# Two transfers of the value weights moved ahead of x6 and x7 in SyncE's queue

### What is the reference?

```python
h = tok(x, W, b)                           # patch embedding: 768 -> 256
h = h + attn(layernorm(h))                 # 16 heads of 64; relu(v); softmax over the top 10% of scores
h = h + ffn(layernorm(h))                  # gated recurrence over the 64 images, then tanh
# attn: q, k, v = split(x @ W_qkv.T)       # W_v is 1024 x 256: the value weights, in_v_w
# step: f, i = sigmoid(..); g = tanh(..); c = f * c + i * g
```

### What does the change do?

`v0` and `v1` (512 KB each) are issued ahead of `x6` and `x7` (384 KB each) instead of behind them. They wait for nothing; x6 waits for the split of x2, x7 for that of x3. All engines' lists of work stay as they are.

```diff
-LOADS = ("x0 tok0 tok1 x1 x2 tokb x3 x4 x5 x6 x7 v0 v1 q0 q1 x8 x9 k0 own0 k1 own1 out0 own2 x10 x11 out1 own3 x12 "
+LOADS = ("x0 tok0 tok1 x1 x2 tokb x3 x4 x5 v0 v1 x6 x7 q0 q1 x8 x9 k0 own0 k1 own1 out0 own2 x10 x11 out1 own3 x12 "
```

### What does the profiler show before the change?

The page is one execution under the profiler, slowest core; times in us unless marked ns, Lnnn a source line. Parts: engine busy times, 40 slices in busy tenths (PEclk is TensorE's granted clock), DMA queues, the critical chain, the costliest instruction groups (busy, mean ns, idle before and its releaser), DMA issues.

```text
span 316.8 us, 13862 instructions; the slowest of 8 cores (311.0 to 316.8 us)
## 1 busy us (share of the span) xinstructions
PE 301.2 (95%) x5670; PEld 235.5 (74%) x5670; DVE 242.9 (77%) x850; ACT 185.4 (59%) x424; POOL 141.6 (45%) x285
## 2 busy tenths in 40 slices
PE   6796999999999999999999999999999999999775
PEld 4684767777778877777797788796777787778763
DVE  5647978997977848888849698899798768898434
ACT  4538878896457737648557458656564755452111
POOL 0085973673765774735755343541653222200000
PEclk9988888899889999999999999999999999999755
DMA  6999993100511132100006000010000000000002
GB/s 166 259 232 354 316 291 120 57 2 4 152 40 72 53 103 56 57 4 5 4 4 204 5 6 5 7 52 4 4 3 6 4 4 5 2 4 2 5 2 68
DMA packets 8579, 21.75 MB, mean 69 GB/s; under 512 B 1474, under 2 KB 2626, under 8 KB 8516
## 3 DMA queue, kind: packets, MB, share of 16 engines
q1 hardware_dynamic: 8372, 20.73, 22.1%
q10 hardware_dynamic: 144, 0.13, 0.1%
HBM read 19.80 MB, written 0.52 MB: 64 GB/s over the span
## 4 chain that ended last, share of the span: by engine, by line
PE 84%; DVE 6%; DMA 6%; ACT 1%; SPq 1%; issue 1%; POOL 0%; DVEq 0%
PE p_v L602 9%; PE p_v L606 9%; PE p_v L605 9%; PE p_embed L602 6%; PE p_embed L606 5%; PE p_embed L605 5%; PE p_gates L814 5%; PE p_gates L832 5%; PE p_wide L673 4%; DMA xf<-in_x 3%; PE p_attn L721 3%; DMA stage<-in_v_w 3%; PE p_wide L602 2%; PE p_wide L606 2%; PE p_wide L605 2%; PE p_turn L635 2%
## 5 line engine op out<-in xcount | busy, mean ns | idle before, releaser
L538 POOL TENSOR_TENSOR xs_lo<-xf,xs_hi 128x256 f16<-128x256 f32 x81 | 57.8, 734 | 18.3 <-ACT xs_hi L910 18.3
L602 PE MATMUL p_v<-vw_hi,zt_hi 128*128 128x512 f16 x128 | 49.7, 389 | 2.5 <-DVE vw_lo L1022 2.5
L606 PE MATMUL p_v<-vw_hi,zt_lo 128*128 128x512 f16 x128 | 49.6, 388 | 0.0
L605 PE MATMUL p_v<-vw_lo,zt_hi 128*128 128x512 f16 x128 | 49.6, 388 | 0.0
L602 PE MATMUL p_embed<-tokw_hi,xs_hi 128*128 128x256 f16 x168 | 47.3, 282 | 1.5 <-DVE tokw_lo L1022 1.5
L606 PE MATMUL p_embed<-tokw_hi,xs_lo 128*128 128x256 f16 x168 | 47.4, 282 | 0.0
L605 PE MATMUL p_embed<-tokw_lo,xs_hi 128*128 128x256 f16 x168 | 47.3, 282 | 0.0
L928 ACT ACTIVATE vn_hi<-p_v 128x512 f16<-128x512 f32 x64 | 37.7, 594 | 16.3 <-PE p_v L606 15.9
L1022 DVE SCALAR_TENSOR_TENSOR vn_lo<-p_v,vn_hi 128x512 f16<-128x512 f32 x64 | 43.5, 682 | 2.1 <-ACT vn_hi L928 1.5
L910 ACT ACTIVATE xs_hi<-xf 128x768 f16<-128x768 f32 x32 | 26.7, 838 | 12.0 <-DMA xf<-in_x 5.3
L997 ACT ACTIVATE gt<-pre 128x48 f32<-128x48 f32 x54 | 13.0, 241 | 34.6 <-DVE pre L1161 34.4
(11 more groups left out here) (197 smaller groups left out, 1013.2 us busy)
## 6 DMA issues: line engine op xcount, KB each, us to landing
xf<-in_x SPq DMA_DIRECT2D x32, 384.0 KB, 4.9
stage<-in_v_w SPq DMA_DIRECT2D x2, 512.0 KB, 8.6
stage<-in_q_w SPq DMA_DIRECT2D x2, 512.0 KB, 11.2
stage<-in_k_w SPq DMA_DIRECT2D x2, 512.0 KB, 10.9
hown<-h SPq DMA_DIRECT2D x64, 8.0 KB
stage<-in_out_w SPq DMA_DIRECT2D x2, 512.0 KB, 8.4
stage<-in_ffn_w SPq DMA_DIRECT2D x2, 512.0 KB, 7.8
stage<-in_rec_w SPq DMA_DIRECT2D x2, 512.0 KB, 6.0
```

Source lines behind the costliest of these rows:

```text
L538: low = pool.tensor_tensor(xs[1][:, p % XS, cut], xf[:, p % XB, cut], xs[0][:, p % XS, cut], ALU.subtract)
L602: first = pe.matmul(o, sh, mh, start=start, stop=False, skip_group_check=skip)
L605: pe.matmul(o, sh, ml, start=False, stop=False, skip_group_check=skip)
L606: return pe.matmul(o, sl, mh, start=False, stop=stop, skip_group_check=skip)
```

### How long did it take before?

| | before |
|---|---|
| device time, median of 3 | 316.92 us |
| the profiled execution: time, span | 318.37 us, 316.8 us |
| spans of the 8 cores | 311.0 to 316.8 us |
| TensorE busy (matmul) | 301.2 us, 95% |
| VectorE, ScalarE, GpSimd busy | 242.9, 185.4, 141.6 us |
| DMA, whole span | 21.75 MB, mean 69 GB/s |
| median time from issue to landing: x, v weights, q weights | 4.9, 8.6, 11.2 us |

### What was expected?

The prediction took the cores to be bound by arrival around the change. The stage loses about 1.3 us, later waits absorb a quarter, so 316.9 + 1.0 = 317.9 us, range 316.2 to 319.4.

### Did it help?

Change in run time: +0.72%.

| | before | after |
|---|---|---|
| device time, median | 317.05 us (316.89, 316.92, 317.18 and 347.2) | 319.61 us (319.39 to 319.82, 4 runs) |
| ratio, 95% interval | | 1.0072 (1.0049 to 1.0095) |
| the profiled execution: time, span | 318.37, 316.8 us | 319.39, 317.8 us |
| spans of the 8 cores | 311.0 to 316.8 us | 313.7 to 317.8 us |
| TensorE busy | 301.2 us, 95% | 299.5 us, 94% |

The account below looks back on a forecast made before the run.

Parts of the forecast that it names:

- the wait for the value weights set the pace around 28 us: Before the first value product at 28.63 us: TensorE idles 2.48 us, ending a chain through the value weights' landing.
- x6 would be ready at about 22.5 us, by 1.05 MB at 237 GB/s: DMA queue: 1.05 MB moved ahead of x6 need 4.4 us, so x6, split from 18.68 us before, slips.
- this delay passes by turn 0: ScalarE's order: split 6 stands ahead of normal 0, z is ready 1.83 us after its start, turn 0 at 24.5.
- turn 0 and embeds 5 and 6 take some 5.2 us after it: TensorE after turn 0: embeds 5 and 6 take 5.2 us, first value product at about 29.9 us instead of 28.63.
- later waits absorb a quarter: After the first value product: of about 1.3 us lost in the stage, later waits should absorb a quarter.
- The other side that was named, x6 slipping by only 2 us: DMA serves transfers side by side, embeds fill the wait, value product at 28.1 us; about 316.2 us; faster by over 0.2%: 0.16.

### Why was the prediction right on the side and short on the size?

The steps named here are split 6 (ScalarE makes the hi part of x6, the input of image pair 6), normal 0 (ScalarE writes z, the normalized pair 0), turn 0 (TensorE transposes z), embeds 5 and 6 (TensorE's products on x5 and x6) and the value products of pair 0 (TensorE, with the value weights v0 and v1).

The kernel got slower because x6 landed later behind the two value weights (its split started at a mean of 23.4 us instead of 18.5), TensorE then stood 3.2 to 6.2 us with nothing to do, and its clock was at one half for the embeds that followed. With the weights moved ahead of x7 alone, x6 staying first, the ratio was 0.996 (0.993 to 0.999); with the whole change and matmuls on zeros in the wait, which kept the clock at 1.00, the loss in mean core span fell from 1.6 to 0.6 us. The measured ratio of the change is 1.0072 (1.0049 to 1.0095), 2.3 us; 1.0 us was forecast. By the ratio the kernel takes 319.2 us, near the upper end of the range (319.4); the median of its four times, 319.61 us, is above it.

- **That the wait for the value weights set the pace around 28 us.** Right. Before, TensorE idled 2.48 us on the slowest core (0.8 to 3.25 us on the 8) before the first value product. With the weights ahead of x7 alone the kernel gained 0.4%.
- **That x6 would be ready at about 22.5 us, by 1.05 MB at 237 GB/s.** The mechanism held, and the size came within a microsecond on average: split 6 started at 22.3 to 24.6 us, mean 23.4. Its own sum, 18.68 and 4.4, gives 23.1; the 22.5 took 0.6 us off that without a reason, and turn 0 came at a mean of 25.2 us where 24.5 was forecast.
- **That this delay passes by turn 0 (the transposes of pair 0), which waits in ScalarE's list behind split 6.** Right for this kernel: the idle time before turn 0 was 4.98 us and its releaser was z. But it was not the only road. With normal 0 put ahead of split 6, turn 0 went out at 19.77 us on the slowest core and TensorE waited 4.12 us for the lo part of x6 before embed 6 instead; the ratio was still 1.0042 (1.0022 to 1.0062).
- **That turn 0 and embeds 5 and 6 take some 5.2 us after it.** This term was mis-sized, and it is the step that failed. From turn 0 to the first value product core 2 took 7.56 us (25.48 to 33.04), and the 8 cores 6.1 to 7.6 us. In the kernel before it was 5.4 us on the slowest core (20.73 us to the end of embed 6 at 26.15); the forecast of 29.9 us fits that and not its own 24.5 and 5.2, which make 29.7. The 5.2 us were read from a stretch in which TensorE had been busy without a break, at a granted clock of 0.81; behind the wait it was 0.53 on core 2 from 24 to 30 us. So the first value product came at a mean of 32.0 us instead of 28.0: 4.1 us were lost at this point, where 1.3 was forecast. On another chip core 2 took 7.1 us with the change, and 4.4 us when 30 matmuls on zeros filled most of the wait, at a clock of 1.00. The mean core span fell from 312.9 to 311.8 us by it, with 311.25 us for the kernel before.
- **That later waits absorb a quarter.** The share was 40% on core 2, and nothing on core 1 (first value product 4.4 us later, span 4.7 us longer). On core 2 it came with something that was not forecast. The first value product came 3.8 us later (29.22 to 33.04), but the read of pair 1's first value product only 1.9 us (37.89 to 39.76). The kernel before had its own half clock behind its wait, 0.57 from 30 to 34 us where the changed kernel had 0.72. Its span grew by 2.3 us. That 1.0 us and 2.3 us lie no further apart is in part luck: a loss three times the forecast at the first value product met a larger absorption, and the slowest core before belonged to the die whose cores had shown 0.91 to 0.92 from 70 to 100 us, where the changed kernel showed 1.00.

The Trainium skill, "TensorE: Matmul & The Clock Gate", section "What's actually happening", says that a clock gate sets TensorE's rate by how busy it has been lately, so that idling, not heavy use, brings the half rate. The trace agrees: 0.50 after a wait of 4.98 us, and 1.00 in the same place with the wait filled. The other side that was named, x6 slipping by only 2 us, did not come about: split 6 started 4.8 us later. A slip of that size was seen with one value weight ahead of x6 instead of two: its split started at 19.9 to 21.5 us, and no loss was seen in the few runs.

What stays open: how the 2.3 us divide on the first chip, where cores 0 to 3 grew by 3.6 us in the mean and cores 4 to 7 shrank by 1.0. On the chip where it was tried, the change cost 1.6 us of mean core span, of which about 1.1 (standard error 0.3) went with the filled wait; on another chip, with 26 matmuls instead of 30, 1.3 us above the kernel before remained.

### What carries over to other kernels?

A load moved ahead in a queue that is already full pushes the next one back, here by about its own bytes over the rate of that stretch (1.05 MB at 237 GB/s are 4.4 us, and 4.8 us were measured); look at who waits for the one that is pushed, on every engine, before you count what the one that is pulled gains. Move it only past a transfer that has slack: past x7 alone it gained 0.4%, past x6 as well it lost 0.7% (on another chip). When a change makes a wait of several microseconds on TensorE, price the work behind it at half clock too, not only at the rate that the same instructions showed in a busy stretch. And compare core by core: a difference between two slowest cores can hide that they lie on different dies at different clocks.

### What did the runs show of the hardware?

Waits did not all have the same effect. The granted clock fell to one half behind all waits of the change (3.2 to 6.2 us on 8 cores) and behind 4.12 us (ScalarE's normal 0 moved ahead of split 6); it stayed at 1.00 behind waits of 1.63, 1.76 and 1.55 us. In between it came out both ways: one half behind 1.87 and 2.70 us on two cores of the kernel before, 2.43 us (26 matmuls in the wait) and 2.75 us (one value weight ahead of x6); no fall behind 2.48 us in the kernel before, 2.84 us (normal 0 first), and 2.70 and 2.86 us (one value weight ahead). (Ahead of its waits the kernel before stood at 0.81, the kernels of the experiments at 1.00.) So the length of a wait does not decide it by itself. Matmuls on zeros, whose results nobody used, held the clock at 1.00 through 3.44 us of the wait. A 128x256 matmul of embed 5 showed 0.42 us at the half clock, 0.31 us at 0.81 and 0.27 us at 1.00; one started every 0.21, 0.13 and 0.11 us.
